# Cross-attention: block 2's first query projection ahead of the first scores, its mask rows written by GpSimd

## What was changed

PE projects the first half of block 2's queries before the first scores, where it did so in step 1 of block 0. ScalarE's cast and VectorE's low part of it also move ahead of the steps. ScalarE's cast of the first half of block 3's queries moves from ahead of exponential 6 to behind exponential 5, which puts it ahead of the transposed maxima of block 1 (`turn_max(1)`). The two transfers that write block 2's mask rows are gone; GpSimd writes them with two copies, one behind the comparison for block 2 and one behind that for block 3. A semaphore of their own tells of them.

```diff
-SPREAD = 2
+SPREAD = 3
 ...
-            for e in range(HALVES):
-                load_mask(2, e)
             load_one_row(2, s_one_row)
 ...
+            def spread_mask(e):
+                pool.wait_ge(eq_ready, SPREAD)
+                nc.gpsimd.tensor_copy(R[SPREAD - 1][0:KEYS, e * PER_HALF:(e + 1) * PER_HALF, :],
+                                      eq16[(SPREAD - 1) % 2][:, :].unsqueeze(1).to_broadcast([KEYS, PER_HALF, BLOCK])).then_inc(third_mask, 1)
 ...
             eq(2)
+            spread_mask(0)
             eq(3)
+            spread_mask(1)
             norm(0, 0)
 ...  (ScalarE)
             turn_first_max(1)
+            q_hi(2, 0, work_ps[:, :])
 ...
-                    if n == 0 and s in (4, 6):
-                        q_hi(2 + s // 6, s // 2 - 1 if s < 6 else 0, work_ps[:, :])
+                    if n == 0 and s == 4:
+                        q_hi(2, 1, work_ps[:, :])
 ...
                         if s == 1:
-                            q_hi(2, 0, work_ps[:, :])
                             turn_first_max(2)
 ...
+                    if n == 0 and s == 5:
+                        q_hi(3, 0, work_ps[:, :])
                     if s == nm_at(n) and n + 1 < N:
                         turn_max(n + 1)
 ...  (VectorE)
             q_lo(1, 1, q_ps[1][1])
+            q_lo(2, 0, work_ps[:, :])
 ...
-                    if n == 0 and s in (2, 4, 6):
+                    if n == 0 and s in (4, 6):
                         q_lo(2 + s // 6, s // 2 - 1 if s < 6 else 0, work_ps[:, :])
 ...  (TensorE, max_unit)
-                    if m < SPREAD:
+                    if m < SPREAD - 1:
                         pe.wait_ge(first_mask, HALVES * m + max(HALVES_OF_GROUP[g]) + 1)
+                    elif m < SPREAD:
+                        pe.wait_ge(third_mask, max(HALVES_OF_GROUP[g]) + 1)
 ...
             turn_first_max(1)
+            pe.wait_ge(v_ready, 2)
+            project_q(2, 0, work_ps[:, :])
             pe.wait_ge(q_low, HALVES)
 ...
-                        if s == 1:
-                            pe.wait_ge(v_ready, 2)
-                            project_q(2, 0, work_ps[:, :])
```

More of the change, by code:

```diff
@@ L223, in cross_attention @@
         max_done, max_reduced = sem("max_done"), sem("max_reduced")
-        first_mask, warm = sem("first_mask"), sem("warm")
+        first_mask, third_mask = sem("first_mask"), sem("third_mask")
         first_zero, first_done, first_ready = sem("first_zero"), sem("first_done"), sem("first_ready")
@@ L380, in eq @@
                 pool.wait_ge(s_mask[m % 2], 16 * (m // 2 + 1))
-                if m - 2 < SPREAD:
+                if m - 2 < SPREAD - 1:
                     pool.wait_ge(first_mask, HALVES * (m - 1))
+                elif m - 2 < SPREAD:
+                    pool.wait_ge(third_mask, HALVES)
                 else:
```

## The computation

```python
q = split_heads(x @ W_Q.T); k = split_heads(ctx @ W_K.T); v = split_heads(ctx @ W_V.T)
scores = einsum('bhqd,bhkd->bhqk', q, k) / sqrt(16)
scores = where(mask[:, None] == 1, -1e9, scores)
p = softmax(scores, axis=-1)
c = einsum('bhqk,bhkd->bhqd', p, v).transpose(0, 2, 1, 3).reshape(B, S, 256)
out = c @ W_O.T + x
return (out - mean) * rsqrt(var + 1e-5) * gamma + beta
```

## Where the time went without the edit

| what | before |
|---|---|
| time, median of 2 | 177.25 us (176.76 to 177.74) |
| the profiled execution's own time | 176.88 us |
| its span in the profile | 175.1 us |
| PE busy | 151.2 us (86%) |
| DVE busy | 138.7 us (79%) |
| ACT busy | 105.1 us (60%) |
| POOL busy | 94.9 us (54%) |
| mean granted TensorE clock | 0.982 |
| moved by transfers | 30.24 MB |

### Its profile

One profiled execution on the slowest core, in us unless ns is written; L12 is line 12 of the kernel. 1 busy time (PEld: TensorE's weight loads), 2 busy tenths in 40 slices (PEclk: granted clock), 3 DMA queues, 4 the chain that ended last, 5 costly groups with the idle time before them and its releaser, 6 DMA issues.

```text
span 175.1 us, 3586 instructions
## 1 busy us (share of the span) xinstructions
PE 151.2 (86%) x1264; PEld 82.2 (47%) x1264; DVE 138.7 (79%) x309; ACT 105.1 (60%) x140; POOL 94.9 (54%) x124
## 2 busy tenths in 40 slices
PE   7699949697699997999999999998899797899830
PEld 7546525343245553455446444663555462263610
DVE  0967844868499878998998999899989957758990
ACT  3123225652777773879787888776676559794400
POOL 8300440100663551348569968975743886895692
PEclk9999987999999999999999999999999999999996
DMA  5959868788778987986698685749440033030206
GB/s 154 380 143 138 246 94 254 211 195 204 218 187 227 322 208 193 216 225 167 183 249 244 204 229 148 216 172 229 164 158 4 0 123 123 0 124 0 120 0 240
DMA packets 21909, 30.24 MB, mean 173 GB/s; under 512 B 3436, under 2 KB 17436, under 8 KB 21892
## 3 DMA queue, kind: packets, MB, share of 16 engines
q1 hardware_dynamic: 20340, 28.18, 58.5%
q10 hardware_dynamic: 1552, 1.84, 3.9%
HBM read 11.28 MB, written 4.19 MB: 88 GB/s over the span
## 4 chain that ended last, share of the span: by engine, by line
PE 50%; DVE 15%; DMA 10%; issue 9%; POOL 7%; ACT 5%; ACTq 1%; SPq 0%; POOLq 0%
PE pv_ps L988 12%; PE scores_ps L979 9%; DVE neg_max L719 7%; PE max_ps L946 6%; PE work_ps L919 6%; PE work_ps L925 4%; DMA R<-neg_max_t 4%; PE scores_ps L925 4%; DVE ctx_q L727 4%; DMA x_t<-in_x_cols 4%; PE work_ps L1007 3%; DMA R<-first_max_t 2%; PE work_ps L1004 2%; POOL y L424 2%; ACT probs L588 2%
## 5 line engine op out<-in xcount | busy, mean ns | idle before, releaser
L588 ACT ACTIVATE probs<-scores_ps 78x1024 f32<-78x1024 f32 x60 | 60.5, 1016 | 24.8 <-PE scores_ps L979 20.1
L719 DVE TENSOR_REDUCE neg_max<-max_ps 128x6 f16<-128x462 f32 (+1 forms) x84 | 44.7, 560 | 5.5 <-PE max_ps L946 5.4
L403 POOL TENSOR_TENSOR ctx_n<-ctx_q,rden 128x256 f32<-128x256 f32 x31 | 19.8, 639 | 43.8 <-DVE rden L729 43.7
L946 PEld LDWEIGHTS max_ps<-kb,R 125*128 125x128 f16 x512 | 26.3, 99 | 36.2 <-DVE neg_max L719 21.0
L979 PE MATMUL scores_ps<-R,kb 127*78 127x512 f16 x120 | 37.0, 392 | 2.7 <-DMA R<-first_max_t 1.5
L946 PE MATMUL max_ps<-kb,R 125*128 125x77 f16 x512 | 32.5, 201 | 6.1 <-DVE neg_max L719 5.5
L988 PE MATMUL pv_ps<-probs,v_all 78*32 78x512 f32 x248 | 33.0, 604 | 2.6 <-ACT probs L588 1.5
L727 DVE STREAM_TRANSPOSE ctx_q<-pv_ps 128x512 f32<-128x512 f32 x31 | 21.9, 706 | 5.6 <-PE pv_ps L988 5.5
L424 POOL TENSOR_TENSOR y<-y,gamma_sb 128x512 f32<-128x512 f32 x14 | 17.8, 1274 | 3.0 <-ACT y L593 3.0
L386 POOL TENSOR_SCALAR eq<-mask_i 77x512 f16<-77x512 int32 x3 | 5.8, 1927 | 23.2 <-DMA mask_i<-in_mask_cols 23.2
L593 ACT ACTIVATE y<-y,shift,rstd 128x256 f32<-128x256 f32 x28 | 15.1, 591 | 5.1 <-POOL shift L417 5.1
(11 more groups left out here) (105 smaller groups left out, 196.4 us busy)
## 6 DMA issues: line engine op xcount, KB each, us to landing
R<-eq SPq DMA_DIRECT2D x12, 616.0 KB
R<-q SPq DMA_DIRECT2D x46, 128.0 KB
x_t<-in_x_cols SPq DMA_DIRECT2D x8, 512.0 KB, 5.9
y<-in_x SPq DMA_DIRECT2D x8, 512.0 KB, 5.6
out<-y SPq DMA_DIRECT2D x7, 512.0 KB, 2.7
mask_i<-in_mask_cols SPq DMA_DIRECT2D x8, 154.0 KB
out<-y ACTq DMA_DIRECT2D x2, 256.0 KB, 2.1
kb<-k SPq DMA_DIRECT2D x10, 39.0 KB, 3.3
```

The costliest lines, as they stand in the source:

```text
L403: nc.gpsimd.tensor_tensor(ctx_n[:, v, :, u * DK:(u + 1) * DK], ctx_q[:, t % 2, :, 0:DK], rden[:, t % 2, :].unsqueeze(2).to_broadcast([P, C ...
L588: nc.scalar.activation(probs[:, s, :, :], scores_ps[scores_buffer(PAIRS * n + s)[0]][0:COLS, :, :], ACT.Exp).then_inc(exp_done, 1)
L719: nc.vector.tensor_reduce(to[:, t, lo:hi], max_ps[u % 2][:, 0:(hi - lo) * KEYS].rearrange("p (h k) -> p h k", k=KEYS), AX.X, ALU.max, nega ...
L946: last = nc.tensor.matmul(max_ps[u % 2][:, (h - lo) * KEYS:(h - lo + 1) * KEYS], R[m % R_RING][0:MAX_ROW, h, t * P:(t + 1) * P], kb[0:MAX_ ...
```

## Forecast, written ahead of the run

The prediction took TensorE as the bound, idle only by handover where the change acts. Gains of 1.5 + 0.5 + 0.8 = 2.8 us, of which 2.6 were kept, gave 174.6 us, range 172.6 to 177.0.

## Measured

The kernel now needs 0.85% more time.

The change made the kernel slower by 0.85%: the ratio of the kernel after to the kernel before is 1.0085, 95% interval 1.0057 to 1.0112, from executions side by side (medians 179.07 us of 35 and 177.77 us of 34). The forecast was 174.6 us, within 172.6 to 177.0. The profiled executions compare as 179.67 us (span 177.8) to 176.88 us (span 175.1), more than the ratio's 1.5 us, so single spans are read here only for where time goes.

A forecast was written before the change was run, and what follows sets the result against it.

The forecast's parts named there:

- GpSimd writes 4096 elements a partition twice ... an estimated 3.6 us: Block 2's mask rows, written by two GpSimd copies: an estimated 3.6 us each, from a memset of 2048 taking 1.79 us.
- both ... end at 31 us, before its next work at 34.5 us: GpSimd's two mask copies, with block 3's comparison between them, end at 31 us; GpSimd's next work is at 34.5 us.
- The projection fills 1.50 us of idle time, the first scores move by 0.3 us, and 0.5 us of slow clock go: 2.0 us.: Before block 0's first scores: early projection fills TensorE's 1.50 us idle, scores slip 0.3 us, slow-clock loss falls 0.5 us.
- The cast ahead of the transposed maxima, 0.8 us.: Block 3's query cast first: VectorE's pass starts 1.5 us earlier, transposed maxima leave 0.3 us later; counted as 0.8 us.
- what is won before that should reach the end nearly whole: TensorE is busy in all of 9.70 us from 50.3 us, so earlier gains should reach the kernel's end nearly whole.
- The missing transfers help "a little".: Dropping the mask's two transfers puts 1.2 MB less on busy transfer engines, which helps a little; no time given.
- The strongest way to the other side: GpSimd copies take 15.4 us each, its first normalisation starts near 54.6 us, needed near 46; kernel 182 us; slower-by-over-2% chance 0.08.

## Afterwards

### Why the prediction was wrong

The main cause of the slowdown is one collision: a VectorE copy of 0.47 us started 0.39 us behind a GpSimd copy of 3.60 us, stood still until that ended, and took 3.55 us. With that VectorE copy moved two steps later, beside nothing longer than a GpSimd instruction of 0.62 us, and all else as in the change, the kernel took 0.978 of the time before (0.9715 to 0.9847) in place of 1.0085 (1.0057 to 1.0112), and block 1's first exponential came at 48.67 us in place of 53.55 (50.95 before). So the stall cost 4.88 us there and the change's own gain was 2.28 us, which leaves it 2.60 us behind.

- **"GpSimd writes 4096 elements a partition twice ... an estimated 3.6 us".** Right: 3.59 us, from a memset of 2048 elements in 1.79 us.
- **"both ... end at 31 us, before its next work at 34.5 us".** Right in its numbers, and the step that failed. The prediction took the copies as free because they ended before GpSimd was next wanted, and never asked what VectorE does in SBUF (the on-chip memory of the tiles) meanwhile. VectorE's copy of 1248 elements of the tail had stood at 27.43 us in the profile before; GpSimd's second copy, by the prediction's own terms, had to start there too: 19.95 + 1.95 + 3.6 + 1.9 = 27.4 us. The moved cast pass of VectorE (0.69 us at 26.46) put its copy just behind GpSimd's, at 27.84 against 27.45 us. The Trainium skill, "GPSIMD Engine Reference", section Specifications, lists GpSimd's SBUF interfaces as shared with VectorE, with contention for VectorE instructions in a two-port mode or with two SBUF inputs. The traces agree for the copy, which reads and writes SBUF and waits, and for a reduction that reads PSUM (TensorE's result banks; 0.85 us at 27.07, partly beside GpSimd's copy), which doesn't. A copy with its f16 source spread out, every second place, waited as well, 3.48 us, and finished 0.68 us behind GpSimd, against 0.34 us for the packed one. The Trainium skill, "VectorE: DVE Perf Modes", section "What auto-detection actually checks", takes the mode of two ports where a single source and the destination lie in SBUF and their outermost dimensions are even or equal (8 heads here), and asks for a step of one only of the packed modes; by that a spread-out source leaves the packing and keeps both ports, which the doubled 0.68 us and the unchanged wait fit. No run here had a one-port copy in that place, and none had the spread-out copy without a neighbour.

The kernel before had the sign in its own trace:

```profile
3.06 1.79 POOL L447 MEMSET v_all<- 78x2048 f32 x1
...
4.28 0.85 DVE L669 TENSOR_SCALAR eq<-mask_i 77x512 f16<-77x512 int32 x1 [3.43 <-DMA mask_i<-in_mask_cols]
...
11.29 0.41 DVE L669 TENSOR_SCALAR eq<-mask_i 77x512 f16<-77x512 int32 x1
...
47.82 1.15 POOL L391 TENSOR_TENSOR x<-x_t,x 128x512 f16<-128x512 f32 x1 [1.14 <-ACT x L539]
...
48.47 0.84 DVE L777 COPY kb<-tail 77x1248 f16<-77x1248 f16 x1
```

VectorE's mask comparison takes 0.85 us beside GpSimd's memset and 0.41 us alone, and the second tail copy 0.84 us beside GpSimd's subtraction where the first took 0.47 us. In that trace the only VectorE instructions whose length differed by more than 0.1 us from another of the same form were these two forms, both from SBUF to SBUF.

- **The price of the stall.** It is more than the 3.1 us that the copy grew. TensorE idled 3.19 us for a bank of maxima, and then ran at a granted clock of 0.59, 0.50, 0.50 and 0.71 in the four stretches of 2 us from 32 to 40 us (8 matmuls with the values 1.94 us, against 1.07 us before). Between the kernel after and the one with VectorE's copy moved, exponential 2 of block 0 (the third of its eight, counted from 0) starts 3.85 us apart (34.55 and 30.70) and exponential 4 5.42 us apart (41.17 and 35.75): some 1.6 us came after the stall, while the clock was low. At block 1's first exponential 4.88 us were left of the 5.42.
- **The projection fills 1.50 us of idle time, the first scores move by 0.3 us, and 0.5 us of slow clock go: 2.0 us.** Near in its sum, wrong in its parts. The scores moved by 0.42 us and ran at full clock. From TensorE's transpose of the second row of maxima to exponential 2 of block 0, the kernel before took 9.48 us (23.43 to 32.91). With the projection and casts moved and the transfers kept it took 7.67 us (23.67 to 31.34), so 1.8 us were won. But with the mask copies alone, the projection in its old place, it took 7.67 us as well (23.66 to 31.33), since in that execution the clock stayed at 1.00. So the slow clock was the dear part: from the first scores to exponential 2 the kernel before took 7.60 us and the one with the mask copies alone 6.16 us, 1.4 us where 0.5 were counted. And filling the idle time won nothing beyond that: with the projection early TensorE stood idle for 0.92 of the 4.80 us from 25.3 to 30.1 us, with it in its old place at full clock for 0.09. That the sum came out near is luck. The clock was 1.00 over those 4.80 us in all five kernels with the early projection and in one of the three without (0.65 in the other two), one trace each; that the early projection keeps it up is likely, not shown.
- **The cast ahead of the transposed maxima, 0.8 us.** Right in its waits, mis-sized in what it brings. In the kernel after, VectorE's wait of 2.93 us for the cast became 1.34 us and TensorE's wait of 1.57 us behind it 0.66 us. But from exponential 5 to block 1's first exponential the three kernels with the old order of casts took 10.70, 10.70 and 10.71 us, and the five with the new one 9.78, 10.02 (the kernel after), 10.15, 10.56 and 11.10 us: from 0.9 us less to 0.4 us more. With the tail copy moved 0.14 us were left, and TensorE waited 0.58 us there for the row of transposed maxima, whose transfer was issued at 42.66 us and let it go at 48.00; with the projection and casts alone it waited 1.13 us for that row. With the stall away, block 1's first exponential came 2.28 us earlier than before, where all terms add up to 2.8 us.
- **"what is won before that should reach the end nearly whole".** It did not, from kernel to kernel. The step was read from 9.70 us of busy TensorE, from 50.3 us on. Behind that stretch, ahead of block 2's first exponential, TensorE waits for another row of maxima: 1.22 us in the kernel before, 2.04 us with the projection and casts alone, not at all with the tail copy moved, be it in the kernel after or in the kernel before. Of 1.17 us won at block 1 with the projection and casts alone, 0.4 us reached the end; with the tail copy moved in the kernel after, 2.28 us became 3.6; with it moved in the kernel before, nothing won at block 1 became 1.3. What sets this wait stays open. It is this line of the kernel before:

```profile
68.21 0.62 PE L979 MATMUL scores_ps<-R,kb 127*78 127x512 f16 x2 [1.22 <-DMA R<-neg_max_t]
```

- **The missing transfers help "a little".** Not settled. From block 1's first exponential to block 2's the five kernels without the transfers took 16.55 to 17.26 us, and the three with them 17.92 us (the kernel before), 18.74 and 16.51 us. With the mask copies alone the kernel took 0.979 of the time before (0.9708 to 0.9875), with the projection alone 0.993 (0.9868 to 0.9985). But the first had a higher granted clock at its first scores than the kernel before (1.00 against 0.65), which was worth 1.4 us, and the kernel before with only the tail copy moved, which has neither part of the change, came to 0.987 (0.979 to 0.9958), so the intervals don't part the two.
- **The strongest way to the other side** was GpSimd copies of 15.4 us that delay GpSimd's own next work. It lay on the right engine and named the wrong mechanism: the copies kept their estimated length, and what they delayed was another engine. (Its 182 us is also less than its own terms give: 8.6 us of delay on 174.6 are 183.2.)

### What to carry to other kernels

When work moves to GpSimd, read VectorE's timeline across the whole stretch in which it will run, not only GpSimd's next deadline: look for VectorE copies from SBUF to SBUF, and keep them out of that stretch or let them start first. A short instruction that waits inside itself shows as busy time in a profile, so compare the lengths of the same instruction, within the trace before and then between both traces, before looking at waits. Such collisions turn on tenths of a microsecond (0.39 us behind, the kernel lost 0.85%; 0.20 us ahead, it gained 2%), so an order that only happens to miss one isn't safe.

### What the runs showed of the hardware

- VectorE's SBUF-to-SBUF copy had its whole wait inside its own record: 3.55 us busy for 0.47 us of work, with no idle time and no releaser named. It did not share with GpSimd's copy at a slower rate; GpSimd's copy stayed at 3.60 us (3.59 without a neighbour) and VectorE finished 0.34 us behind it.
- GpSimd's tensor-tensor work holds such a copy too, and the length of the wait can be read off: wherever a packed VectorE copy was lengthened behind a GpSimd copy, memset or tensor-tensor instruction, it ended 0.33 to 0.35 us behind it. The second tail copy took 0.84 us in the kernel before (48.47 to 49.31, GpSimd's subtraction 47.82 to 48.97) and 1.37 us in the kernel after (50.85 to 52.22, the subtraction 50.72 to 51.88).
- A GpSimd memset, which reads nothing, holds VectorE as well: in the eight traces VectorE's first mask comparison started between 3.96 and 4.33 us and ended between 5.13 and 5.15 us, 0.28 us behind GpSimd's memset of 2048 elements, while the second, alone, took 0.41 us.
- GpSimd's comparison (int32 in, f16 out, 1.95 us) did not hold a copy that ran wholly inside it (0.47 us); one case.
- The turn passes between two GpSimd instructions. This timeline is that of the kernel with the early projection alone, at the second tail copy:

```profile
45.92 0.62 POOL L403 TENSOR_TENSOR ctx_n<-ctx_q,rden 128x256 f32<-128x256 f32 x1
...
45.99 0.90 DVE L779 COPY kb<-tail 77x1248 f16<-77x1248 f16 x1
...
46.52 1.38 POOL L391 TENSOR_TENSOR x<-x_t,x 128x512 f16<-128x512 f32 x1
```

VectorE's copy ends at 46.89 us, 0.35 us behind GpSimd's first instruction, and GpSimd's next takes 1.38 us, where the same form takes 1.15 us in the kernel before: this time GpSimd waited. The same shows behind the second tail copy of the kernel before, where GpSimd's next instruction took 0.86 us for 0.62.
- Cutting a GpSimd copy of 4096 elements into four raised it from 3.59 to 3.98 us, about 0.13 us for each further instruction.
